# Attention and mixture-of-experts layer on 8 cores: own keys with one added, two load queues, a new order of reciprocals, and expert-weight broadcasts two at a time

## The chip, the cores and the metric

The kernel runs as one program on the 8 cores of one Trainium2 chip, four cores on each of its two dies. Each core holds 512 of the 4096 tokens as its own. The metric is the device time in microseconds of the slowest core.

## The reference, cut to what matters

```python
def attn(x, wq, wk, wv, wo, bo):               # x: (4, 1024, 128), 16 heads of 8
    q, k, v = heads(x @ wq.T), heads(x @ wk.T), heads(x @ wv.T)
    qf, kf = elu(q) + 1, elu(k) + 1             # the features
    denom = sum(qf * sum(kf over tokens)) + 1e-6
    kv = einsum('bhsd,bhse->bhde', kf, v)
    return (einsum('bhsd,bhde->bhse', qf, kv) / denom) @ wo.T + bo
def ffn(x):                                     # 8 experts, 128 -> 256 -> 128
    top 2 of x @ router.T, softmax over the two = combine weights
    y_e = gelu(x @ w1_e.T + b1_e) @ w2_e.T + b2_e
    return sum over e of combine_e * y_e
x = x + attn(layernorm(x)); x = x + ffn(layernorm(x))
```

## The kernel before

Everything is written by hand in five instruction streams, one for each engine and one for SyncE's DMA queue (SP); the order in each stream is the order of the code, and semaphores tie them together. A core keeps 512 own tokens (tiles 0 to 3 of 128) and also reads the 512 other tokens of its batch (tiles 4 to 7), since keys and values are summed over the whole sequence.

**Loads.** SP issues own tokens (`x_own_in`), other tokens (`x_other_in`), wk (`wk_in`), the other attention weights, small weights, the own tokens transposed, and w1 and w2 of the experts.

**Keys and queries.** TensorE (PE) transposes the other tokens as they come (L641), centers wk by a product with `center` (L647), and makes the other keys (L654), which VectorE (DVE) scales by the deviations afterwards (L440). Own tokens are normalized first (`xs`, GpSimd computes the deviations with `pow`), transposed (L660), copied out of PSUM by ScalarE (ACT, L335), and multiplied by the centered wk (L672) and wq (L675). Between these PE centers wq, wv and the router (L664 to L667). Matmuls on a tile of ones (`keep_busy`, L632) fill PE's time at the start. A feature elu(z)+1 is min(exp(z), 1) + max(z, 0): ACT computes an Exp and a Relu (L343 to L347), DVE joins them (L453, L464).

**Attention.** The sum over all tokens of key feature times normalized token is 8 products (L683), copied by ACT to `knT`. From it come the sum of keys (L702) and kv (L703). Denominators (L710) are inverted by DVE (L480), each reciprocal is repeated over the 8 columns of its head by ACT (`rden_rows`, L356), transposed by PE (L717) and multiplied by DVE with the query features (L487). ACT copies `w_both` (L361), the product of kv, wo and router. PE adds the residual (L679) and the attention (L730) for four token tiles; DVE and ACT normalize each (L492 to L504, L368 to L380).

**Experts.** Each expert has two tiles of 128 hidden values. A product in full accuracy is made of three with split operands (L759, L760, L763, and L794, L795, L798 on the way out). ACT applies Gelu twice for each tile (`hidden_hi` L400, the whole L401), DVE takes the difference (`hidden_lo`, L536), and PE works two experts ahead of its outputs. GpSimd (POOL) makes the split operands of w1 and w2; ACT makes two of w2's upper parts (L319).

**Combine weights.** DVE ranks the logits (L556 to L577), ACT gives a Tanh (L405), DVE the `combine` tile (L582), PE transposes it (L775), DVE halves it (L586). SP stores it to DRAM (L214) and, once it is there, loads each expert's row back to all 128 partitions, 8 loads of 256 KB, one behind the other without waits (L218). DVE multiplies each expert's output with its load (`weigh`, L593), in its stream between two `hidden_lo`. POOL adds six of the products, DVE the last two (L620, L601), and SP stores the output (L223).

Of the kernel before, what the change touches and what calls it, by code (L numbers as in the profile page):

```python
# [5 lines left out]
P = 128  # L6
# [12 lines left out]
def attention_moe_program(nc, x_tok, xT, wkT, w_attn, smalls, w1T, w2T, out, E, F):  # L19
# [21 lines left out]
    COMBINE_AT = 2  # L41
    W_PARTS = 4
    WARM = 10

    with ExitStack() as ctx:
# [3 lines left out]
        def sem(name):  # L49
# [24 lines left out]
        minus_half = sb("minus_half", [P, OWN])  # L74
        ln_eps = sb("ln_eps", [P, 1])
        unused = sb("unused", [P, 1])

        wkc = sb("wkc", [P, D])
        wqv = sb("wqv", [P, 2 * D])
# [10 lines left out]
        k_pos = sb("k_pos", [P, TILES, D])  # L90
        kf = sb("kf", [P, TILES, D])
        q_pos = sb("q_pos", [P, HW])
# [44 lines left out]
        k_own_ps, k_other_ps = bank[1], [bank[2], bank[0]]  # L137
        exp_own_ps, exp_other_ps, exp_q_ps = bank[2], [bank[3], bank[6]], bank[0]
# [16 lines left out]
            one_set consts masks wkc_ps_done wkc_done wqv_ps_done wqv_done woc_ps_done woc_done mean_rstd_done shift_done router_ps_done router_done  # L155
            stats_done moments_done var_done rstd1_done xs_act xs_dve xs_other xT_other_ps_done xT_other_done
            xsT_ps_done xsT_done k_own_ps_done k_other_ps_done q_ps_done k_other_done k_own_pos k_other_pos q_pos_done
# [43 lines left out]
        def _(sp):  # L201
            half = OWN * D
            sp.dma_start(x_sb[:, 0:OWN, :].rearrange("p j d -> p (j d)"), x_tok[:, 0:half]).then_inc(s["x_own_in"], 16)
            sp.dma_start(x_sb[:, OWN:TILES, :].rearrange("p j d -> p (j d)"), x_tok[:, half:2 * half]).then_inc(s["x_other_in"], 16)
            sp.dma_start(wk_sb[:, :], wkT).then_inc(s["wk_in"], 16)
            sp.dma_start(w_attn_sb[:, :], w_attn).then_inc(s["w_attn_in"], 16)
# [20 lines left out]
        def _(pool):  # L227
# [7 lines left out]
            g.memset(ln_eps[:, :], LN_EPS)  # L235
            g.memset(eps_spread[:, :], DEN_EPS / P)
# [51 lines left out]
            def w2_lower(n, own_upper):  # L288
                if own_upper:
                    pool.wait_ge(s["w2_in"], 16)  # L290
                    g.tensor_copy(w2_hi[:, part(n)], w2_sb[:, part(n)]).then_inc(w2_hi_done[n], 1)
# [22 lines left out]
        def _(act):  # L314
            A = nc.scalar

            def w2_upper(n):
                act.wait_ge(s["w2_in"], 16)
                A.activation(w2_hi[:, part(n)], w2_sb[:, part(n)], ACT.Copy).then_inc(w2_hi_done[n], 1)  # L319
# [4 lines left out]

            act.wait_ge(s["wkc_ps_done"], 1)
            A.activation(wkc[:, :], wkc_ps, ACT.Copy).then_inc(s["wkc_done"], 1)
# [15 lines left out]
            act.wait_ge(s["k_own_ps_done"], 1)  # L342
            A.activation(exp_own_ps[:, :], k_own_ps[:, :], ACT.Exp).then_inc(s["exp_k_own"], 1)  # L343
            A.activation(k_pos[:, 0:OWN, :].rearrange("p j d -> p (j d)"), k_own_ps[:, :], ACT.Relu).then_inc(s["k_own_pos"], 1)
            act.wait_ge(s["q_ps_done"], 1)
            A.activation(exp_q_ps[:, :], q_ps[:, :], ACT.Exp).then_inc(s["exp_q_done"], 1)
            A.activation(q_pos[:, :], q_ps[:, :], ACT.Relu).then_inc(s["q_pos_done"], 1)  # L347
# [45 lines left out]
            def gelu_hi_then_whole(i, c):  # L393
# [6 lines left out]
                A.activation(hidden_hi[:, i % SPLITS, c, :], h[:, :], ACT.Gelu, bias=smalls_sb[:, k:k + 1]).then_inc(s["hi_done"], 1)  # L400
                A.activation(h[:, :], h[:, :], ACT.Gelu, bias=smalls_sb[:, k:k + 1]).then_inc(s["gelu_done"], 1)  # L401

            gelu_hi_then_whole(0, 0)
            act.wait_ge(s["gaps_done"], 1)
            A.activation(tanh_gaps[:, :, :], gaps[:, :, :], ACT.Tanh, scale=0.5).then_inc(s["tanh_done"], 1)  # L405
            gelu_hi_then_whole(0, 1)
            for i in range(1, E):
                for c in range(FC):
                    gelu_hi_then_whole(i, c)

        @block.vector
        def _(dve):
# [18 lines left out]

            dve.wait_ge(s["shift_done"], 1)
# [9 lines left out]
            dve.wait_ge(s["wqv_ps_done"], 1)  # L442
            V.tensor_copy(wqv[:, :], wqv_ps).then_inc(s["wqv_done"], 1)
            for h in range(2):
                t = slice(2 * h, 2 * h + 2)
                dve.wait_ge(s["k_other_done"], h + 1)
                V.tensor_scalar(k_pos[:, OWN + 2 * h:OWN + 2 * h + 2, :], k_other[:, t, :], 0.0, None, ALU.max).then_inc(s["k_other_pos"], 1)
            def key_features(exp_ps, half, h, exp_done, pos_done, n, done):

                t = slice(half * OWN + 2 * h, half * OWN + 2 * h + 2)  # L450
                dve.wait_ge(s[exp_done], n)
                dve.wait_ge(s[pos_done], n)
                V.scalar_tensor_tensor(kf[:, t, :], exp_ps.rearrange("p (j d) -> p j d", d=D), 1.0,  # L453
# [410 lines left out]
```

## Time and profile before

| | us |
|---|---|
| median of 3 runs (51.2 to 51.42) | 51.34 |
| the profiled execution, device time | 51.79 |
| its span, first to last instruction, slowest core (core 7) | 50.0 |
| span of the quickest core (core 1) | 48.5 |
| PE busy in the span | 43.1 |
| ACT busy | 32.7 |
| DVE busy | 32.6 |
| POOL busy | 30.4 |

The profile shows one execution. The page and the chain of waits are those of core 7. What stands around the span is 1.8 us (51.79 less 50.0). A line L12 is line 12 of the kernel before. All starts are microseconds from the span's start of the core in question.

### The profile page before, as it was taken

The page shows a single profiled execution, that of the slowest core. Times are in us where ns is not written, and L with a number is a line of the kernel's source. Part 1 is how long each engine was busy: PE and PEld are TensorE (multiplying, and loading weights), DVE is VectorE, ACT ScalarE, POOL GpSimd, SP SyncE. Part 2 cuts the span into 40 slices and gives each one's busy share as a digit, 9 for nine tenths or more (in the row PEclk, how much of TensorE's full clock was granted, in tenths as well). Part 3 has the DMA queues.
Part 4 walks back from the last instruction along what each step waited for, and adds up shares of the span by engine and source line. Part 5 has one row for each costly group of instructions (what it writes and reads, how often), then busy time and mean ns, then how long its engine had stood idle before and what let it go on. Part 6 is the DMA issues. An engine that isn't in the chain of part 4 may idle for free.

```text
span 50.0 us, 824 instructions; the slowest of 8 cores (48.5 to 50.0 us)
## 1 busy us (share of the span) xinstructions
PE 43.1 (86%) x243; PEld 36.5 (73%) x243; DVE 32.6 (65%) x98; ACT 32.7 (65%) x66; POOL 30.4 (61%) x57
## 2 busy tenths in 40 slices
PE   2999999999999979779999999999986999997000
PEld 2999999987889967179948778788745788786000
DVE  0006974693845258779977555659079999999820
ACT  3600148559586497695799999999999959700000
POOL 5890388999999999991039980004609965964000
PEclk9999999999999999999999999999999999999975
DMA  0099799999300000000000015599999400000032
GB/s 0 20 310 284 176 262 339 354 321 354 164 0 13 7 0 0 0 0 0 0 7 9 4 33 89 75 203 175 266 290 382 184 2 0 0 0 0 0 116 94
DMA packets 2645, 5.66 MB, mean 113 GB/s; under 512 B 304, under 2 KB 976, under 8 KB 2384
## 3 DMA queue, kind: packets, MB, share of 16 engines
q1 hardware_dynamic: 2640, 5.61, 38.4%
q8 instruction: 2, 0.03, 0.3%
q14 instruction: 3, 0.02, 0.1%
HBM read 5.33 MB, written 0.28 MB: 112 GB/s over the span
## 4 chain that ended last, share of the span: by engine, by line
PE 40%; DMA 19%; DVE 18%; issue 8%; ACT 8%; SPq 1%; DVEq 0%; ACTq 0%
DMA combine_all<-combine_dram 16%; PE bank L632 12%; DVE hidden_lo L536 8%; DVE weighted_y L593 7%; PE bank L683 4%; DMA combine_dram<-combineT 3%; PE bank L710 2%; PE bank L672 2%; PE bank L759 2%; PE bank L654 2%; PE bank L675 2%; PE bank L641 2%; PE bank L679 2%; DVE acc L620 1%; ACT hidden_hi L400 1%
## 5 line engine op out<-in xcount | busy, mean ns | idle before, releaser
L400 ACT ACTIVATE hidden_hi<-bank,smalls_sb 128x512 fp32r<-128x512 f32 x16 | 12.3, 769 | 1.4 <-PE bank L763 1.4
L311 POOL TENSOR_TENSOR acc<-acc,weighted_y 128x512 f32<-128x512 f32 x6 | 7.7, 1291 | 8.0 <-DVE weighted_y L593 7.9
L536 DVE TENSOR_TENSOR hidden_lo<-bank,hidden_hi 128x512 fp32r<-128x512 f32 x16 | 10.7, 684 | 2.4 <-ACT bank L401 2.3
L401 ACT ACTIVATE bank<-bank,smalls_sb 128x512 f32<-128x512 f32 x16 | 11.9, 746 | 0.0
L759 PE MATMUL bank<-xn_hi,w_hi 128*128 128x512 f32 (+1 forms) x20 | 7.4, 371 | 1.2 <-DVE hidden_lo L536 0.6
L593 DVE SCALAR_TENSOR_TENSOR weighted_y<-bank,smalls_sb,combine_all 128x512 f32<-128x512 f32 (+1 forms) x9 | 6.1, 686 | 2.1 <-DMA combine_all<-combine_dram 2.1
L632 PE MATMUL bank<-one 128*128 128x128 f32 x30 | 6.4, 394 | 1.0 <-DVE one L415 1.0
L760 PE MATMUL bank<-xn_hi,w_lo 128*128 128x512 f32 (+1 forms) x20 | 7.0, 349 | 0.0
L763 PE MATMUL bank<-xn_lo,w_hi 128*128 128x512 f32 (+1 forms) x20 | 6.8, 348 | 0.0
L632 PEld LDWEIGHTS bank<-one 128*128 128x128 f32 x30 | 6.1, 303 | 1.0 <-DVE one L415 1.0
L794 PE MATMUL bank<-hidden_hi,w_hi 128*128 128x512 f32 (+1 forms) x18 | 6.6, 371 | 0.0
L795 PE MATMUL bank<-hidden_hi,w_lo 128*128 128x512 f32 (+1 forms) x18 | 6.6, 370 | 0.0
L759 PEld LDWEIGHTS bank<-xn_hi,w_hi 128*128 128x128 f32 x20 | 3.8, 188 | 2.3 <-DVE hidden_lo L536 1.1
L285 POOL TENSOR_TENSOR w_lo<-w_sb,w_hi 128x512 fp32r<-128x512 f32 x4 | 5.1, 1269 | 0.3
L798 PE MATMUL bank<-hidden_lo,w_hi 128*128 128x512 f32 (+1 forms) x18 | 5.2, 370 | 0.0
L293 POOL TENSOR_TENSOR w_lo<-w_sb,w_hi 128x512 fp32r<-128x512 f32 x4 | 5.1, 1286 | 0.2
L763 PEld LDWEIGHTS bank<-xn_lo,w_hi 128*128 128x128 f32 x20 | 3.7, 188 | 0.6
L760 PEld LDWEIGHTS bank<-xn_hi,w_lo 128*128 128x128 f32 x20 | 3.8, 189 | 0.4
L794 PEld LDWEIGHTS bank<-hidden_hi,w_hi 128*128 128x128 f32 x18 | 3.4, 188 | 0.7
L420 DVE BATCH_NORM_STATS2 parts<-x_sb 128x6 f32<-128x128 f32 x8 | 1.7, 280 | 3.3 <-DMA x_sb<-x_tok 3.3
L795 PEld LDWEIGHTS bank<-hidden_hi,w_lo 128*128 128x128 f32 x18 | 3.4, 188 | 0.7
L798 PEld LDWEIGHTS bank<-hidden_lo,w_hi 128*128 128x128 f32 x18 | 3.3, 189 | 0.7
(132 smaller groups left out, 76.8 us busy)
## 6 DMA issues: line engine op xcount, KB each, us to landing
combine_all<-combine_dram SPq DMA_DIRECT2D x8, 256.0 KB, 8.6
w_sb<-w1T SPq DMA_DIRECT2D x1, 1024.0 KB, 7.9
w_sb<-w2T SPq DMA_DIRECT2D x1, 1024.0 KB, 10.1
x_sb<-x_tok SPq DMA_DIRECT2D x2, 256.0 KB, 3.5
xT_sb<-xT SPq DMA_DIRECT2D x1, 256.0 KB, 5.5
out<-acc SPq DMA_DIRECT2D x2, 128.0 KB, 1.7
w_attn_sb<-w_attn SPq DMA_DIRECT2D x1, 192.0 KB, 4.0
smalls_sb<-smalls SPq DMA_DIRECT2D x1, 80.0 KB, 4.4
```

Source lines behind the costliest of these rows:

```text
L311: g.tensor_tensor(acc[:, :], acc[:, :], weighted_y[:, e, :], ALU.add).then_inc(s["added"], 1)
L400: A.activation(hidden_hi[:, i % SPLITS, c, :], h[:, :], ACT.Gelu, bias=smalls_sb[:, k:k + 1]).then_inc(s["hi_done"], 1)
L401: A.activation(h[:, :], h[:, :], ACT.Gelu, bias=smalls_sb[:, k:k + 1]).then_inc(s["gelu_done"], 1)
L536: V.tensor_tensor(hidden_lo[:, i % SPLITS, c, :], h_ps[n][:, :], hidden_hi[:, i % SPLITS, c, :].bitcast(F32), ALU.subtract)\
L593: V.scalar_tensor_tensor(weighted_y[:, e, t], y_ps[n][:, t], smalls_sb[:, B2 + e:B2 + e + 1], combine_all[:, e, t], ALU.add, ALU.mult).the ...
L632: T.matmul(spare[:, 0:P], one[:, :].broadcast_to([P, P]), one[:, :].broadcast_to([P, P]), start=True, stop=True)
L759: T.matmul(dst, w1_hi[:, chunk(i, c)], xn2_hi[:, t], start=True, stop=False)
L760: T.matmul(dst, w1_lo[:, chunk(i, c)], xn2_hi[:, t], start=False, stop=False)
L763: return T.matmul(h_ps[nth(i, c)][:, t], w1_hi[:, chunk(i, c)], xn2_lo[:, t], start=False, stop=True)
L794: T.matmul(dst, w2_hi[:, chunk(i, c)], hidden_hi[:, i % SPLITS, c, t], start=(c == 0), stop=False)
L795: T.matmul(dst, w2_lo[:, chunk(i, c)], hidden_hi[:, i % SPLITS, c, t], start=False, stop=False)
L798: last = T.matmul(dst, w2_hi[:, chunk(i, c)], hidden_lo[:, i % SPLITS, c, t], start=False, stop=(c == FC - 1))
```

## The change

**Own keys and queries.** wk and wq get one added to every centered weight (`wk_one`, and the first half of `wqv`). The kernel takes from its products z + 1 instead of z, so a feature is max(min(exp((z+1) - 1), 1), z + 1). ACT's two Relus go, its Exps get a bias tile of minus one and write to SBUF, and DVE reads the product itself from PSUM. Own keys now come in two halves, each in its bank. The other keys are as before.

**Two load queues.** The other tokens and the attention weights are issued by ACT's queue ahead of its first activation; the rest stays on SP, wk second.

**PE's order at the start.** wk is centered ahead of the transposes of the other tokens, wq, wv and router behind them, and the product of router and wo (`woc`, L700 before) behind the other keys. `keep_busy` is called with 2 instead of 3 at its last place.

**Reciprocals' order.** ACT repeats both halves of the reciprocals and then copies `w_both`. PE makes the output weights right behind the denominators and two of the four residual products later.

**Tanh and combine.** Tanh stands between the two Gelus of the first tile. DVE computes `combine`, then the second half of the accumulator's start, then halves the transposed `combine`, and only then takes the first `hidden_lo`.

**Paired broadcasts.** From the third on, an expert's load waits until the one two before has landed.

**POOL.** All of w2's split operands are made by POOL; w2's first quarter stands ahead of w1's last.

```diff
@@ SP
             sp.dma_start(x_sb[:, 0:OWN, :]..., x_tok[:, 0:half]).then_inc(s["x_own_in"], 16)
-            sp.dma_start(x_sb[:, OWN:TILES, :]..., x_tok[:, half:2 * half]).then_inc(s["x_other_in"], 16)
             sp.dma_start(wk_sb[:, :], wkT).then_inc(s["wk_in"], 16)
-            sp.dma_start(w_attn_sb[:, :], w_attn).then_inc(s["w_attn_in"], 16)
...
             for e in range(E):
+                if e >= COMBINE_LOADS:          # COMBINE_LOADS = 2
+                    sp.wait_ge(comb_in[e - COMBINE_LOADS], 16)
@@ POOL
-            for n in range(W_PARTS):
-                w1_parts(n)
-            w2_lower(0, False)
-            w2_lower(1, False)
+            w1_parts(0); w1_parts(1); w1_parts(2); w2_parts(0); w1_parts(3)
             pool.wait_ge(s["combine_done"], 1)
-            w2_lower(2, True)
-            w2_lower(3, True)
+            w2_parts(1); w2_parts(2); w2_parts(3)
@@ ACT
+            act.dma_start(x_sb[:, OWN:TILES, :]...).then_inc(s["x_other_in"], 16)
+            act.dma_start(w_attn_sb[:, :], w_attn).then_inc(s["w_attn_in"], 16)
+            A.activation(wk_one[:, :], wkc_ps, ACT.Identity, bias=one[:, :]).then_inc(s["wk_one_done"], 1)
...
-            A.activation(exp_own_ps[:, :], k_own_ps[:, :], ACT.Exp)
-            A.activation(k_pos[:, 0:OWN, :]..., k_own_ps[:, :], ACT.Relu)
+            for h in range(2):
+                act.wait_ge(s["k_own_ps_done"], h + 1)
+                A.activation(exp_own[:, cols(2 * h, 2)], k_own_ps[h][:, PAIR], ACT.Exp, bias=minus_one[:, :])
-            A.activation(exp_q_ps[:, :], q_ps[:, :], ACT.Exp)
-            A.activation(q_pos[:, :], q_ps[:, :], ACT.Relu)
+            A.activation(exp_q[:, :], q_ps[:, :], ACT.Exp, bias=minus_one[:, :])
...
             reciprocal_columns(0)
+            reciprocal_columns(1)
             act.wait_ge(s["w_ps_done"], 2)
             A.activation(w_both[:, :], w_ps, ACT.Copy)
-            reciprocal_columns(1)
-            w2_upper(0)
-            w2_upper(1)
@@ DVE
+            V.tensor_scalar(wqv[:, cols(0)], wqv_ps[:, cols(0)], 1.0, None, ALU.add)     # ahead of xs
+            V.tensor_copy(wqv[:, cols(1)], wqv_ps[:, cols(1)]).then_inc(s["wqv_done"], 1)
...
-                V.scalar_tensor_tensor(kf, exp, 1.0, k_pos, ALU.min, ALU.add)            # own keys
+                V.scalar_tensor_tensor(kf, exp_own, 1.0, k_own_ps[h], ALU.min, ALU.max)
...
-            start_of_sum(1)
             after(selected)
             dve.wait_ge(s["tanh_done"], 1)
             V.scalar_tensor_tensor(combine...).then_inc(s["combine_done"], 1)
-            lo(0, 0)
+            start_of_sum(1)
             dve.wait_ge(s["combT_ps_done"], 1)
             V.tensor_scalar(combineT[:, :], combT_ps, 0.5, None, ALU.mult)
```

PE's stream from the denominators to the attention, before. `ksum_heads` marks the denominators, `center,x_boT` a residual, `kvT_heads` the output weights, `ident,rden_rows` a half of the reciprocals, `w_both,qsT` the attention:

```order
L710 MATMUL bank<-ksum_heads,qfT 128x16 x3
L679 MATMUL bank<-center,x_boT 128x136 [waits x_boT_done]
L679 MATMUL bank<-center,x_boT 128x136
L723 MATMUL bank<-w_attn_sb,kvT_heads 128x128 [waits woc_done,kvT_done]
L724 MATMUL bank<-woc,kvT_heads 128x136
L679 MATMUL bank<-center,x_boT 128x136
L717 MATMUL bank<-ident,rden_rows 128x128 [waits rden_rows_done]
L717 MATMUL bank<-ident,rden_rows 128x128
L717 MATMUL bank<-ident,rden_rows 128x128 [waits rden_rows_done]
L717 MATMUL bank<-ident,rden_rows 128x128
L679 MATMUL bank<-center,x_boT 128x136
L730 MATMUL bank<-w_both,qsT 128x136 [waits qsT_done,w_done]
```

The same place now:

```order
L716 MATMUL bank<-ksum_heads,qfT 128x16 x3
L729 MATMUL bank<-w_attn_sb,kvT_heads 128x128 [waits woc_done,kvT_done]
L730 MATMUL bank<-woc,kvT_heads 128x136
L723 MATMUL bank<-ident,rden_rows 128x128 [waits rden_rows_done]
L723 MATMUL bank<-ident,rden_rows 128x128
L687 MATMUL bank<-center,x_boT 128x136 [waits x_boT_done]
L723 MATMUL bank<-ident,rden_rows 128x128 [waits rden_rows_done]
L723 MATMUL bank<-ident,rden_rows 128x128
L687 MATMUL bank<-center,x_boT 128x136
L736 MATMUL bank<-w_both,qsT 128x136 [waits qsT_done,w_done]
L736 MATMUL bank<-w_both,qsT 128x136
L687 MATMUL bank<-center,x_boT 128x136 x2
```

The output weights moved ahead of all residuals, and two residuals to behind the first half of the attention.

PE's stream at the start, now, from the centering of wk (`wk_sb,center`) to the first own keys (`wk_one,xsT`):

```order
L643 MATMUL bank<-wk_sb,center 128x128 [waits consts,wk_in]
L636 MATMUL bank<-one 128x128 x2
L650 MATMUL bank<-ident,x_sb 128x128 [waits x_other_in,consts]
...
L655 MATMUL bank<-w_attn_sb,center 128x128 [waits w_attn_in]
L656 MATMUL bank<-w_attn_sb,center 128x128
L658 MATMUL bank<-smalls_sb,center 128x8 [waits small_in]
L664 MATMUL bank<-wkc,xT_other 128x128 [waits xT_other_done,wkc_done]
...
L667 MATMUL bank<-center,smalls_sb 128x136 [waits router_done]
L672 MATMUL bank<-ident,xs 128x128 [waits xs_act]
...
L680 MATMUL bank<-wk_one,xsT 128x128 [waits xsT_done,k_other_done,wk_one_done]
```

Before, the two centerings with `w_attn_sb` and the one with `smalls_sb` stood between the transposes of `xs` and the own keys; nothing stands there now, and `center,smalls_sb` came in from behind the sum over the keys.

SP's queue behind the store of the combine weights, now (before, the same 8 loads with a wait at the first alone):

```order
L216 DMA combine_dram<-combineT 32x128 [waits combT_done]
L222 DMA combine_all<-combine_dram 128x512 [waits comb_stored]
L222 DMA combine_all<-combine_dram 128x512
L222 DMA combine_all<-combine_dram 128x512 [waits comb_in0]
L222 DMA combine_all<-combine_dram 128x512 [waits comb_in1]
...
L222 DMA combine_all<-combine_dram 128x512 [waits comb_in5]
```

Each of the last six loads got a wait for the landing of the load two before it.

## Rows read from the trace of the kernel before

**Rows 1.** Spans of cores: us from first to last instruction, mean granted TensorE clock.

```profile
core 2: 49.4 us, clock 0.981
core 7: 50.0 us, clock 0.980
```

**Rows 2.** Chain of waits of core 7: start us, us, what.

```profile
7.46 0.67 PE bank L632 x6
...
10.03 0.99 PE bank L672 x8
...
11.88 2.00 PE bank L683 x16
...
14.25 0.31 PE bank L700 x2
...
15.12 1.03 PE bank L710 x8
16.16 0.56 PE bank L679 x4
...
18.63 0.48 PE bank L730 x4
```

**Rows 3.** Timeline of ACT, core 7: start, us, operation, idle before and its releaser.

```profile
14.21 1.28 ACT L351 ACT_TABLE_LOAD   x1
...
16.14 0.42 ACT L356 ACTIVATE rden_rows<-rden 128x256 f32<-128x256 f32 x1 [0.43 <-DVE rden L480]
17.21 0.39 ACT L361 ACTIVATE w_both<-bank 128x264 f32<-128x264 f32 x1 [0.65 <-PE bank L724]
```

**Rows 4.** Timeline of DVE, core 7: the reciprocals, and the start of the second layer norm.

```profile
15.75 0.81 DVE L480 RECIPROCAL rden<-bank 128x32 f32<-128x32 f32 x2 [0.42 <-PE bank L710]
...
19.45 0.30 DVE L492 BATCH_NORM_STATS2 parts<-bank 128x6 f32<-128x128 f32 x1
```

**Rows 5.** Timelines of PE and ACT, core 7: matmuls that the sum names.

```profile
20.64 0.41 PE L753 MATMUL bank<-ident,xn 128*128 128x128 f32 x2
...
25.32 0.40 PE L763 MATMUL bank<-xn_lo,w_hi 128*128 128x512 f32 x1
25.82 0.29 PE L775 MATMUL bank<-ident,combine 128*32 128x128 f32 x1
```

**Rows 6.** Timeline of ACT, core 7, at the first hidden tile.

```profile
24.65 0.65 ACT L401 ACTIVATE bank<-bank,smalls_sb 128x512 f32<-128x512 f32 x1
25.22 0.23 ACT L405 ACTIVATE tanh_gaps<-gaps 128x32 f32<-128x32 f32 x1
```

**Rows 7.** Timelines of core 7 where DVE and PE wait for a load.

```profile
36.56 0.75 DVE L593 SCALAR_TENSOR_TENSOR weighted_y<-bank,smalls_sb,combine_all 128x512 f32<-128x512 f32 x1 [1.57 <-DMA combine_all<-combine_dram]
...
37.97 0.50 PE L759 MATMUL bank<-xn_hi,w_hi 128*128 128x512 f32 x1 [0.64 <-DVE hidden_lo L536]
```

**Rows 8.** Tile combine_all, cores 7 and 3: its 8 loads, us from issue to landing.

```profile
DMA to landing us min/median/max: 5.6/8.6/9.0
...
DMA to landing us min/median/max: 4.0/6.0/8.3
```

**Rows 9.** Core 3, no wait for a load: queue of SP, and DVE's last weighings.

```profile
27.55 3.65 SPq L218 DMA_DIRECT2D combine_all<-combine_dram  x8
...
43.30 1.19 DVE L593 SCALAR_TENSOR_TENSOR weighted_y<-bank,smalls_sb,combine_all 128x512 f32<-128x512 f32 x2
```

**Rows 10.** Stretches of core 7: the engines' busy time, PE's clock, DMA share, GB/s.

```profile
29.50:33.00 3.50, 3.50 (x17) 2.81 (x16) 2.10 (x4) 3.50 (x8) 0.26 (x1) 1.00 0.49 91
37.50:39.00 1.50, 1.03 (x4) 0.86 (x5) 1.50 (x3) 1.50 (x4) 1.36 (x2) 1.00 1.02 380
```

**Rows 11.** Issues of the page with their time to landing, core 1's wait for wk and its own keys.

```profile
x_sb<-x_tok SPq DMA_DIRECT2D x2, 256.0 KB, 3.5
...
6.38 0.30 PEld L647 LDWEIGHTS bank<-wk_sb,center 128*128 128x128 f32 x2 [0.28 <-DMA wk_sb<-wkT]
...
9.27 0.86 PEld L672 LDWEIGHTS bank<-wkc,xsT 128*128 128x128 f32 x7
```

More of the change, by code:

```diff
@@ L315, in _ @@
             A = nc.scalar
-            def w2_upper(n):
-                act.wait_ge(s["w2_in"], 16)
-                A.activation(w2_hi[:, part(n)], w2_sb[:, part(n)], ACT.Copy).then_inc(w2_hi_done[n], 1)
+            half = OWN * D
+            act.dma_start(x_sb[:, OWN:TILES, :].rearrange("p j d -> p (j d)"), x_tok[:, half:2 * half]).then_inc(s["x_other_in"], 16)
+            act.dma_start(w_attn_sb[:, :], w_attn).then_inc(s["w_attn_in"], 16)
+            act.wait_ge(s["wkc_ps_done"], 1)
+            A.activation(wkc[:, :], wkc_ps, ACT.Copy).then_inc(s["wkc_done"], 1)
+            act.wait_ge(s["one_set"], 1)
+            A.activation(wk_one[:, :], wkc_ps, ACT.Identity, bias=one[:, :]).then_inc(s["wk_one_done"], 1)
             for h in range(2):
@@ L400, in gelu_hi_then_whole @@
                 A.activation(hidden_hi[:, i % SPLITS, c, :], h[:, :], ACT.Gelu, bias=smalls_sb[:, k:k + 1]).then_inc(s["hi_done"], 1)
+                if i == 0 and c == 0:
+                    act.wait_ge(s["gaps_done"], 1)
+                    A.activation(tanh_gaps[:, :, :], gaps[:, :, :], ACT.Tanh, scale=0.5).then_inc(s["tanh_done"], 1)
                 A.activation(h[:, :], h[:, :], ACT.Gelu, bias=smalls_sb[:, k:k + 1]).then_inc(s["gelu_done"], 1)
[L403 to L407, printed above, removed]
+            for i in range(E):
                 for c in range(FC):
@@ L635, in _ @@
             keep_busy(WARM, bank[7])
+            pe.wait_ge(s["wk_in"], 16)
+            pe.wait_ge(s["consts"], 3)
+            T.matmul(wkc_ps, center[:, 0:D], wk_sb[:, 0:D], start=True, stop=True).then_inc(s["wkc_ps_done"], 1)
+            keep_busy(2, bank[7])
             pe.wait_ge(s["consts"], 4)
@@ L643, in _ @@
             keep_busy(2, bank[7])
-            pe.wait_ge(s["wk_in"], 16)
-            pe.wait_ge(s["consts"], 3)
-            T.matmul(wkc_ps, center[:, 0:D], wk_sb[:, 0:D], start=True, stop=True).then_inc(s["wkc_ps_done"], 1)
-            keep_busy(3, bank[7])
+            pe.wait_ge(s["w_attn_in"], 16)
+            T.matmul(wqv_ps[:, cols(0)], center[:, 0:D], w_attn_sb[:, 0:D], start=True, stop=True)
+            T.matmul(wqv_ps[:, cols(1)], center[:, 0:D], w_attn_sb[:, D:2 * D], start=True, stop=True).then_inc(s["wqv_ps_done"], 1)
+            pe.wait_ge(s["small_in"], 16)
+            T.matmul(router_ps, center[:, 0:D], smalls_sb[:, ROUTER:ROUTER + E], start=True, stop=True).then_inc(s["router_ps_done"], 1)
             pe.wait_ge(s["wkc_done"], 1)
@@ L655, in _ @@
                 last.then_inc(s["k_other_ps_done"], 1)
+            pe.wait_ge(s["router_done"], 1)
+            T.matmul(woc_ps, wo_sb, center[:, :], start=True, stop=True).then_inc(s["woc_ps_done"], 1)
             for h, scaled in enumerate(("xs_act", "xs_dve")):
@@ L661, in _ @@
                 last.then_inc(s["xsT_ps_done"], 1)
[L663 to L667 removed]
+            pe.wait_ge(s["wk_one_done"], 1)
+            pe.wait_ge(s["k_other_done"], 1)
             for h in range(2):
@@ L671, in _ @@
                 for j in pairs[h]:
-                    last = T.matmul(k_own_ps[:, cols(j)], xsT[:, cols(j)], wkc[:, :], start=True, stop=True)
-            last.then_inc(s["k_own_ps_done"], 1)
+                    last = T.matmul(k_own_ps[h][:, cols(j % 2)], xsT[:, cols(j)], wk_one[:, :], start=True, stop=True)
+                last.then_inc(s["k_own_ps_done"], 1)
             pe.wait_ge(s["wqv_done"], 1)
```

92 lines of the change are left out of this document (45 added, 47 removed).

## The prediction

> **What bounds the kernel now.** I read the spans of the cores first, then the chain of waits of the slowest core, then the timelines of the engines around each place that the change touches. Core 7 ends last, with a span of 50.0 us, and core 2 is next with 49.4 [rows 1]. The chain shows three sorts of stretch. Up to 14 us it is PE's stream, piece after piece: own keys from 10.03, then the sum over the keys from 11.88 to 13.88 [rows 2]. From there to the second layer norm it passes between PE, ACT and DVE, where each waits for a short step of another [rows 3, 4]. From 26 us on PE is busy with the experts, and the chain leaves it for the loads of the combine weights. What matters there is what PE loses: DVE waits for a load until 36.56, a `hidden_lo` behind it is late, and PE idles 0.64 us before it starts at 37.97 [rows 7]. Core 3, whose loads come earlier [rows 8], has no such wait. So the time is PE's order at the start, a relay in the middle, and PE again, with one stall that the loads make.
>
> **Start: PE's order and the keys.** The Relus that go from ACT and the shorter Exps lie beside the sum over the keys, where PE runs 2.00 us without a gap [rows 2]; the two Exps that stay are ready before it needs them. I cost them at nothing, and the cover is that PE stretch. What counts is PE's work ahead of the own keys. It gains the product for `woc`, 0.31, and loses one call of keep_busy of the three that take 0.67, so 0.22 [rows 2]. Before, the centering of wq, wv and router ran while ACT copied the transposed own tokens. Now nothing lies there, and PE waits for a copy of half a bank, 0.42 by the row of that shape [rows 3], less the 0.22 in which it still transposes the other half (two passes of 0.11), about 0.25 with the hand-overs. Sum: 0.31 - 0.22 + 0.25 = +0.34. Bounds: 0 if DVE's and ACT's other work had been the wait, and +1.1 on a core where wk comes late, since everything on PE now stands behind wk. Core 1 shows that wait: its centering of wk starts at 6.38, on the landing, and its own keys at 9.27 [rows 11]. Now 28 passes of 0.11 to 0.12, `woc` and the copy lie between, 3.3 + 0.3 + 0.4, so its own keys would start at 10.4, 1.1 later. I take +0.35: SP issues wk one place earlier, and the slowest core does not show that wait.
>
> The second queue takes about one issue off wk's time in SP. ACT's two issues and its first table load end long before its first copy, so they are hidden. In the trace all of this data passes through the core's DMA engines, which are 0.49 to 1.02 busy in the stretches shown [rows 10]. The Trainium skill (DMA: Bandwidth & Descriptors, Issuing engines are not separate DMA queues) says that DMAs of several issuing engines run on the same 16 DMA engines and interleave, so that the second queue saves issue time only; by it own tokens, which now share the engines with the other tokens, could land up to one load's data later. That result is a rival below.
>
> **Middle: the relay.** Behind the sum over the keys PE runs `woc`, 0.31 from 14.25 [rows 2], while ACT has copied knT by 14.21 [rows 3]. Without it the sum of keys starts some 0.2 earlier. DVE's copy of `woc` also goes from in front of `ksum_heads`, another 0.1 or so. I take -0.34, bounds 0.2 and 0.4. The cover below it holds: ACT's table load starts with that copy at 14.21 and takes 1.28, and a first use of 0.2 follows, so ACT is free 1.5 us later; the first `rden_rows` starts at 16.14, 0.43 after ACT fell idle [rows 3]. So 0.34 fits, and little more would.
>
> Denominators end at 15.12 + 1.03 = 16.15, call it E; a residual is half of the 0.56 behind them, 0.28; and a pass of 128 or 136 columns is 0.12, an eighth of 0.99 [rows 2]. DVE's two reciprocals end at 16.56 = E+0.4 [rows 4]. Before, ACT's order was half 0, then `w_both` at 17.21, which waited for PE's residuals and output weights, then half 1 [rows 3]. Now, step by step: output weights E to E+0.47; half 1 of `rden_rows` E+0.44 to E+0.8; `w_both` to E+1.2. PE: transposes of half 0 to E+0.7, a residual of 0.28 to E+0.97, transposes of half 1 to E+1.2, a residual to E+1.47, attention 0 to E+1.7, two residuals to E+2.27, attention 1 to E+2.5. Before, the attention ran in one block and ended at 18.63 + 0.48 = 19.11, E+2.95 [rows 2]. DVE's statistics of the second half then start 0.15 after their product, at E+2.55. Before they started at 19.45, E+3.3, because DVE still did the first half [rows 4]. The rest (aggregate, reciprocal, scale, transpose) takes from 19.45 to 20.64 as before [rows 4, 5]. So the transposes of the normalized tokens start at E+3.75 instead of E+4.5: -0.7. Bounds 0.45 (attention 1 alone) and 0.75.
>
> **Tanh and the combine weights.** Tanh stood behind the whole Gelu and started at 25.22; that Gelu started at 24.65 [rows 6]. It moves 0.57 up and `combine` with it. PE waited for `combine` before its transpose: the product at 25.32 takes 0.23 until the next can start, and the transpose starts at 25.82 [rows 5]. This gap of 0.27 closes: -0.28. The store and the loads start 0.42 earlier, 0.14 more than PE's stream. The whole Gelu is later by the Tanh, at most 0.23 [rows 6], and its difference on DVE stands behind `combineT`; PE uses it only behind four products of expert 0 and all of expert 2's, so both cost nothing. POOL takes over two casts of w2; expert 0's quarter comes earlier than before in its stream, and the others are asked for from expert 2's output on: nothing.
>
> **The loads in pairs.** This is the unknown. In core 3 the first load is issued at 27.55 and the weighing of expert 6 starts at 43.30, at 15.75 behind it [rows 9]; with the 0.14 above, 15.9. Loads 0, 2, 4, 6 now form a chain, each issued when the one before has landed, so four landings must fit into 15.9: up to 4.0 us each costs nothing, and above it the end moves by four times the excess. The first load took 4.0 in core 3 and 5.6 in core 7 [rows 8]. A load of the same size of own tokens took 3.5 [rows 11]. Four of 3.5 are 14.0, no cost, and 1.9 spare. Four of 5.6 are 22.4, +6.5. I take 4.05, next to core 3's 4.0, so four are 16.2: +0.3. My reason is that in core 7 the loads behind the first take 8.6 in the median and 9.0 at most [rows 8]: they share the engines with up to seven others, and with two in flight this sharing goes. With it goes PE's idle time of 0.64 in core 7 [rows 7].
>
> **Sum.** For core 7: +0.35 - 0.34 - 0.70 - 0.28 - 0.64 = -1.6, span 48.4. For core 2, without the stall: 49.4 - 0.97 = 48.4. Both then take the +0.3: slowest core 48.7, 1.3 less than 50.0. The profiled execution was 51.79, so it becomes 50.5. It is 0.45 above the median of 51.34, and part of that may be core 7's stall, so I take 1.15 off the median: **50.2 us**.
>
> **Rivals.**
> *A, the pairs are too slow (slower).* The place is the queue of SP, and the price four landings. Against 15.9 and a gain of 1.6 without it, it decides from (15.9 + 1.6) / 4 = 4.4 us a landing. For it speaks the rate: core 7's engines moved 91 GB/s at a share of 0.49 while the first loads were due, and 380 at 1.02 when the last were [rows 10], as if many rows must be in flight for a good rate. All 128 partitions read the same 2 KB. At 5.0 a landing it costs 4.1, so 51.34 - 1.6 + 4.1 = 53.8; at 5.6 56.2. Against it speak core 3's 4.0 and the later landings of core 7. The weighings of experts 6 and 7 would wait for DMA. The Trainium skill (DMA: Bandwidth & Descriptors, Latency and other measured facts) says that HBM is reached in 0.2 us on average and 2 us at high load, and that a lighter load makes the fixed cost smaller. By it landings become shorter with two in flight, and this rival falls; the 91 GB/s at a low share do not look like a high load.
> *B, the start eats the gain.* Everything on PE waits for wk, and own tokens share the engines. If wk lands as late as in core 1 [rows 11], the own keys move by 1.1 instead of 0.35 and the rest gains 1.3: 51.34 - 0.2 - 0.2 = 50.9, to 51.2 if own tokens are late too. The second queue then doesn't do what it is named for. The page's rule of interleaving gives the same.
> *C, all goes better.* Loads in pairs land in 3.5, PE's start is neutral: 51.34 - 1.95 = 49.4.
>
> **How the numbers follow.** Forecast 0.35, B 0.19, C 0.12, A (landings above 4.4) 0.34. Of the forecast 0.01 lies within 0.5%, which is about what a measurement of this kernel can tell from no change; of B 0.05; of A 0.03. Faster by over 0.5%: 0.34 + 0.14 + 0.12 = 0.60. Within: 0.09. Slower: 0.31. The likeliest case's own range is 49.6 to 50.9. The range for 8 in 10 leaves out the quickest few per cent and A from 5.0 a landing on: 49.3 to 53.6.
>
> **What would show it.** Right: the first own-key product near 10.3 in core 7; transposes of normalized tokens about 0.7 us closer to the end of the denominators; no gap at the transpose of `combine`; landings near 4 us, and no wait of DVE for a load after expert 1. Wrong: landings above 4.4 with DVE waiting at experts 4 to 7 (A); wk's centering on a landing after 6 us (B); ACT's table load as the releaser of `rden_rows`, which would halve the first middle term; or a `hidden_lo` of the first expert late on DVE, with PE waiting for it.

## The result, and the profile after

| | before | after |
|---|---|---|
| median, us | 51.34 (51.2 to 51.42) | 53.48 (53.25 to 55.68) |
| ratio, 95% interval | | 1.0405 [1.0353, 1.0456] |
| profiled execution / its span | 51.79 / 50.0 | 53.25 / 51.5 |

The changed kernel is 4% slower. The prediction said faster, 50.2 us; the time lies in its range of 49.3 to 53.6, the direction does not. Ratios are of executions that no slower clock on one die disturbs; a kernel that had one such execution or none is told by its times alone.

Spans of cores, changed kernel, the answer to [rows 1]:

```profile
core 0: 51.5 us, clock 0.967
...
core 5: 48.2 us, clock 0.989
...
core 7: 51.5 us, clock 0.998
```

Core 5 became quicker than any core before (48.2 against 48.5), three others 1.5 us slower than the slowest before. So the gains exist, and something else strikes some of the cores. PE's timeline in core 0, the page's core, answers to [rows 2, 5]:

```profile
7.40 0.49 PE L643 MATMUL bank<-wk_sb,center 128*128 128x128 f32 x2 [2.01 <-DMA wk_sb<-wkT]
...
9.62 0.63 PE L655 MATMUL bank<-w_attn_sb,center 128*128 128x128 f32 x2
10.04 0.63 PE L656 MATMUL bank<-w_attn_sb,center 128*128 128x128 f32 x2
...
13.43 1.13 PE L680 MATMUL bank<-wk_one,xsT 128*128 128x128 f32 x8 [0.35 <-ACT xsT L343]
...
17.57 0.39 PE L708 MATMUL bank<-ones,knT 128*128 128x16 f32 x2
...
20.85 0.70 PE L736 MATMUL bank<-w_both,qsT 128*128 128x136 f32 x4
21.39 0.63 PE L687 MATMUL bank<-center,x_boT 128*128 128x136 f32 x4
21.85 0.63 PE L736 MATMUL bank<-w_both,qsT 128*128 128x136 f32 x4
...
23.40 0.41 PE L759 MATMUL bank<-ident,xn 128*128 128x128 f32 x2
...
28.08 0.39 PE L769 MATMUL bank<-xn_lo,w_hi 128*128 128x512 f32 x1
28.31 0.27 PE L781 MATMUL bank<-ident,combine 128*32 128x128 f32 x1
```

PE waits 2.01 us for wk, and the own keys start at 13.43, where they started at 9.88 in core 7 before (10.03 in its chain, [rows 2]). The chain of waits of core 0 leads back from there to the load of wk:

```profile
1.23 6.13 DMA wk_sb<-wkT
...
15.41 1.78 PE bank L691 x16
```

And in a stretch of the same core, behind that wait (columns as in [rows 10]; the third number from the end is the granted clock):

```profile
7.00:8.50 1.50, 1.10 (x9) 1.10 (x10) 1.43 (x11) 0.54 (x2) 0.05 (x1) 0.98 1.07 337
8.50:11.50 3.00, 3.00 (x16) 3.00 (x15) 2.01 (x14) 1.65 (x4) 2.66 (x6) 0.50 0.96 336
```

For 3 us PE has a granted clock of 0.50, the 1.2 GHz level, after 2 us of idleness. The two centerings with `w_attn_sb` start 0.42 apart in core 0, where they were 0.23 apart before (9.29 and 9.52 in core 7).

Not every core goes this way. Core 3 waited 2.08 us for wk and fell to the lower level like core 0; core 4 waited 2.13 us and stayed at 1.00. Core 7 waited only 0.56 us, and its granted clock reads 1.00 in every stretch from 5.00 to 13.50, yet its passes start 0.21 us apart up to 10.38, and 0.12 apart behind that. PE of cores 4 and 7:

```profile
7.74 0.49 PE L643 MATMUL bank<-wk_sb,center 128*128 128x128 f32 x2 [2.13 <-DMA wk_sb<-wkT]
...
12.14 1.13 PE L680 MATMUL bank<-wk_one,xsT 128*128 128x128 f32 x8 [0.35 <-ACT xsT L343]
```

```profile
6.17 0.79 PE L643 MATMUL bank<-wk_sb,center 128*128 128x128 f32 x2 [0.56 <-DMA wk_sb<-wkT]
...
9.32 0.63 PE L655 MATMUL bank<-w_attn_sb,center 128*128 128x128 f32 x2
9.74 0.64 PE L656 MATMUL bank<-w_attn_sb,center 128*128 128x128 f32 x2
...
10.38 1.14 PE L664 MATMUL bank<-wkc,xT_other 128*128 128x128 f32 x8
...
12.54 1.13 PE L680 MATMUL bank<-wk_one,xsT 128*128 128x128 f32 x8 [0.24 <-DVE k_other L450]
```

From wk's centering to the own keys core 4 takes 4.40 us, core 0 6.03 and core 7 6.37. The issues of the page, core 0 (KB, us to landing), with [rows 11] in mind, where own and other tokens took 3.5:

```profile
x_sb<-x_tok ACTq DMA_DIRECT2D x1, 256.0 KB, 6.2
x_sb<-x_tok SPq DMA_DIRECT2D x1, 256.0 KB, 6.1
```

In core 5, the quickest, the same two took 3.8 and 3.6, in core 7 3.8 and 3.4. The loads of the expert weights, cores 0 and 7, answer to [rows 8]:

```profile
DMA to landing us min/median/max: 3.0/3.4/3.7
...
DMA to landing us min/median/max: 3.2/3.8/5.6
```

Two at a time they land in 3.4 us in core 0, where core 7 before took 8.6, and core 0 has no wait for them. Core 7 has a late one, at the last expert:

```profile
46.86 0.48 DVE L596 SCALAR_TENSOR_TENSOR weighted_y<-bank,smalls_sb,combine_all 128x256 f32<-128x256 f32 x1 [0.75 <-DMA combine_all<-combine_dram]
```

**The balance**, slowest core before (7) against slowest after (0), by stages: own keys +3.55 (9.88 to 13.43); own keys to the sum of keys -0.38 (4.52 to 4.14); from there to the transposes of normalized tokens -0.41 (6.24 to 5.83); from there to the first load of weights -0.42 (7.36 to 6.94); from there to the store of the output -0.77 (19.00 to 18.23); the rest -0.07. Sum +1.5, the spans' 50.0 to 51.5. Behind the start the stages come to -2.05 (my terms there to -1.66), though the second of them gained less than forecast, -0.41 where I had -0.70. The start took 3.55.

### The profile page after: what moved, and what is told of

It is laid out like the page before. It is cut to its first block, busy times and chain, and to the rows that moved or that the text cites. A ratio compares the mean times of both kernels' runs of the same rounds, so it can differ in the third digit from the quotient of the medians.

```text
span 51.5 us, 821 instructions; the slowest of 8 cores (48.2 to 51.5 us)
## 1 busy us (share of the span) xinstructions
PE 43.5 (84%) x241; PEld 37.1 (72%) x241; DVE 32.9 (64%) x99; ACT 31.6 (61%) x64; POOL 31.8 (62%) x60
## 4 chain that ended last, share of the span: by engine, by line
PE 35%; ACT 33%; DMA 12%; DVE 8%; issue 5%; ACTq 1%; SPq 1%; DVEq 0%
ACT hidden_hi L406 19%; DMA wk_sb<-wkT 12%; ACT bank L410 12%; DVE weighted_y L596 4%; PE bank L691 3%; PE bank L664 3%; PE bank L636 3%; PE bank L680 2%; PE bank L736 2%; PE bank L716 2%; PE bank L765 2%; PE bank L687 2%; PE bank L683 2%; PE bank L753 2%; DVE hidden_lo L540 1%
## 5 line engine op out<-in xcount | busy, mean ns | idle before, releaser
L406 ACT ACTIVATE hidden_hi<-bank,smalls_sb 128x512 fp32r<-128x512 f32 x16 | 12.8, 803 | 0.8 <-PE bank L769 0.8
L410 ACT ACTIVATE bank<-bank,smalls_sb 128x512 f32<-128x512 f32 x16 | 12.5, 781 | 0.0
L268 POOL TENSOR_TENSOR rstd<-var_eps,minus_half 128x4 f32<-128x4 f32 x2 | 2.1, 1030 | 4.6 <-DVE var_eps L433 4.6
L295 POOL CAST w_hi<-w_sb 128x512 fp32r<-128x512 f32 x4 | 2.5, 614 | 3.4 <-DVE combine L585 3.4
```

## Experiments

**1. The queues, each way.** `one_queue` is the changed kernel with all first loads on SP in the old order; `one_queue_wk` has wk second. `before_two_queues` is the kernel before with the two queues alone.

```diff
# before_two_queues
-            sp.dma_start(x_sb[:, OWN:TILES, :]...); sp.dma_start(w_attn_sb[:, :], w_attn)
+            act.dma_start(x_sb[:, OWN:TILES, :]...); act.dma_start(w_attn_sb[:, :], w_attn)
```

> The changed kernel with one part undone: all eight first loads are issued by SP again, in the order of the kernel before (own tokens, other tokens, wk, attention weights, ...). Theory Q (the two load queues make the first loads land late, at 6.1 to 6.9 us instead of 3.4 to 4.2, and PE then idles and falls to the slower clock level): own keys start near 9.7 instead of 12 to 13.4 in the slowest cores, and with the middle's gain of 0.8 and combine's of 0.4 kept, the time is 50.0 to 50.4 us. Rival O (PE's new order, with wk's centering ahead of everything, makes the start late, the queue does not matter): own keys stay behind 11.5 and the time is 52.5 to 53.5.

> As the changed kernel, but SP issues all loads alone, in the order own tokens, wk, other tokens, attention weights, ... (wk one place earlier than before, since PE now centers it first). Theory Q: like the single queue in the old order, 50.0 to 50.4, with wk's centering up to 0.3 earlier and the transposes of the other tokens up to 0.5 later. Rival O: 52.5 to 53.5. A third reading, that wk ahead of the other tokens is itself what hurts, would give 50.8 or more here beside 50.2 in the old order.

> The kernel before with one part of the change alone: ACT issues the other tokens and the attention weights, SP the rest. Theory Q: own tokens land at 6 us or later, their statistics and the own keys come 2 to 3 us later, time 53.5 to 54.5. Rival O: 51.2 to 51.5, as before, since PE's order is the old one.

Measured: `one_queue` 52.70, ratio to before 1.0232 [1.0162, 1.0303]; `one_queue_wk` 54.15 (52.30 to 54.53); `before_two_queues` 52.61, 1.0219 [1.0126, 1.0313]. The second queue alone costs 1.1 us in the kernel before, less than my 2 to 3, and its removal gives back only 0.8. Neither run with a single queue came near the 50.0 to 50.4 that I expected. Timelines of DVE and PE, `before_two_queues`, core 0:

```profile
6.40 0.87 DVE L422 BATCH_NORM_STATS2 parts<-x_sb 128x6 f32<-128x128 f32 x4 [5.48 <-DMA x_sb<-x_tok]
```

```profile
6.70 0.63 PE L643 MATMUL bank<-ident,x_sb 128*128 128x128 f32 x4 [1.51 <-DMA x_sb<-x_tok]
...
10.55 0.65 PE L662 MATMUL bank<-ident,xs 128*128 128x128 f32 x4 [0.99 <-ACT xs L332]
...
11.63 1.14 PE L674 MATMUL bank<-wkc,xsT 128*128 128x128 f32 x8
```

The statistics start at 6.40; in the kernel before they start at 3.48 to 4.22 in all cores. The own keys start at 11.63, 1.75 later than in its slowest core. So theory Q is right for the late landing, but it is not the whole: in `one_queue` own keys still start at 11.03 to 11.09 in three cores, on a wk at 6.6 to 6.7, and its slowest core loses again at the end. That core's queue:

```profile
28.07 15.40 SPq L224 DMA_DIRECT2D combine_all<-combine_dram  x8
47.98 1.19 SPq L229 DMA_DIRECT2D out<-acc  x2
```

From the first load to the store it takes 19.9 us, where core 1 of the same run, without a wait, takes 18.2. In `one_queue_wk` wk's centering starts early in every core (4.75 to 5.41), and its slow cores, 2 and 7, lose at the last experts too. Two more causes had to be looked for.

**2. The pairs.** `before_pairs` is the kernel before with the pairs alone; `changed_no_pairs` and `one_queue_no_pairs` have `COMBINE_LOADS = 8`.

```diff
             for e in range(E):
+                if e >= COMBINE_LOADS:
+                    sp.wait_ge(comb_in[e - COMBINE_LOADS], 16)
```

> The kernel before with one part of the change alone: from the third on, each load of an expert's weights waits for the landing of the load two before it. If pairs land in 3.0 to 3.8 us as in the changed kernel, core 7's wait of 1.57 us at expert 1 and PE's idle 0.64 go, and nothing else changes: 50.9 to 51.2. If the pairs alone cost something that the changed kernel hides (loads of experts 6 and 7 late): 51.5 or more.

> The changed kernel with the pairs alone undone: all eight loads of the expert weights are issued without waits between them; the two load queues stay. Theory S (cores that start late and at different times land a pair in 3.0 to 3.7 us, so the pairs cost nothing here, while they cost in the single-queue kernel, where the cores run in step and a landing takes up to 6 us): no change against the changed kernel, 53.0 to 53.7. Rival P (the pairs cost the same everywhere): 0.5 or more less, 52.3 to 52.8.

> The changed kernel with the load queue and the pairs both undone; PE's order at the start, the keys with one added, the reciprocals' order and the early Tanh stay. In the run with the queue alone undone, core 5 went from its first load of weights (28.07) to the store of the output (47.98) in 19.9 us, where 18.1 is what cores without a wait take. Theory S+Q: that 1.8 goes, 52.7 - 1.8 = 50.9, range 50.5 to 51.2. Rival: the slowness lies in PE's new start (own keys at 9.7 to 11.1 instead of 9.2 to 9.9) and only 0.5 comes back: 52.0 or more.

Measured: `before_pairs` 1.0087 [1.0032, 1.0143], with times from 51.79 up to 56.57; my expectation of a gain was wrong. `changed_no_pairs` 1.0342 [1.0263, 1.0420], its two quickest times 53.25 and 53.49, so no cost of the pairs shows in the changed kernel (theory S); the intervals of the two kernels overlap, and a few tenths of a microsecond are not excluded. `one_queue_no_pairs` 53.49 (51.91 to 56.09), not 50.9, and its quickest execution lies above my range too: in its profile wk landed just before 7.60 in one core with a single queue, PE had waited 2.67 us and fell to the lower level, and own keys came at 13.56. That pointed at PE's order.

**3. PE's order, and the clock.** `before_wk_first` is the kernel before with wk's centering and its copy ahead of the other tokens' transposes. `changed_busy_start` is the changed kernel with `WARM = 20`. `changed_wk_later` is the changed kernel, queues and pairs kept, with the centering behind the transposes again.

```diff
# before_wk_first, PE (ACT's copy of wkc likewise)
             keep_busy(WARM, bank[7])
+            pe.wait_ge(s["wk_in"], 16)
+            T.matmul(wkc_ps, center[:, 0:D], wk_sb[:, 0:D], ...)
+            keep_busy(3, bank[7])
             pe.wait_ge(s["x_other_in"], 16)
...                                              # transposes
-            (the three lines above stood here)
```

> The kernel before with one part of the change alone: PE centers wk, and ACT copies it, ahead of the transposes of the other tokens; SP issues all loads in the old order, wk third. Theory O (wk lands between 5 and 7.6 us, the other tokens earlier; before, PE transposed them while it waited, and now everything stands behind wk, in some cores long enough for the lower clock level): own keys at 9.2 to 13.4 depending on the core, slowest core 0.8 to 2.5 later, time 52.2 to 53.8. Rival: wk lands in time in all cores and the order costs nothing, 51.2 to 51.6.

> The changed kernel with 20 instead of 10 matmuls on a tile of ones at its beginning, which keeps PE busy until about 7.6 us, past the latest landing of wk (7.4 to 7.7). Theory K (PE's idle time of 2 us ahead of wk's centering makes the granted clock fall to the lower level, and the passes behind it take 0.43 instead of 0.22 us until about 11.5): no lower level at the start, passes of 0.22 throughout, own keys at 12.2 to 12.6 in all cores instead of 13.4 in the latest, time 52.0 to 52.7. Rival W (only the wait itself counts, or the level falls for another reason): own keys stay at 13.4 in the latest cores and the time is 53.3 to 53.8.

> The changed kernel with its two load queues and its pairs, but PE centers wk behind the transposes of the other tokens again, and ACT copies it there (PE also waits for the copy of wk with one added, 0.2). Theory B (both parts of the start count, the late landing through the second queue and the new order behind wk): the late cores still wait for other tokens and wk until 6.5 to 7.7, so the transposes hide little of it and own keys come at 12.5 to 13.4; 52.8 to 53.6. Rival O (the order alone makes the loss): own keys at 10.5 to 11.5 and 51.3 to 52.2.

`before_wk_first` took 53.30 (52.09 to 54.00), where the kernel before, timed beside it, took 50.86 to 51.76. PE in its slowest core, 4:

```profile
7.13 0.49 PE L639 MATMUL bank<-wk_sb,center 128*128 128x128 f32 x2 [1.99 <-DMA wk_sb<-wkT]
...
8.30 1.06 PE L646 MATMUL bank<-ident,x_sb 128*128 128x128 f32 x4
...
12.56 1.14 PE L672 MATMUL bank<-wkc,xsT 128*128 128x128 f32 x8
```

wk is issued third on the only queue and landed 5.4 us after its issue in this core (3.4 to 3.5 in cores 0 and 7); in the kernel before the same wait is filled by transposes and seen by nobody. Behind the wait of 1.99 us the granted clock of this core is 0.50 from 8.0 to 11.0. Theory O holds for the start. `changed_busy_start`, PE of core 0:

```profile
8.35 0.39 PE L643 MATMUL bank<-wk_sb,center 128*128 128x128 f32 x2
...
9.02 0.60 PE L650 MATMUL bank<-ident,x_sb 128*128 128x128 f32 x4
...
12.64 1.13 PE L680 MATMUL bank<-wk_one,xsT 128*128 128x128 f32 x8 [0.35 <-ACT xsT L343]
```

Kept busy, PE stays at the full level, and wk's centering to the own keys takes 4.29 or 4.30 us in all eight cores; in the changed kernel it was 6.03 in core 0, and 4.40 to 6.37 over the cores. So the lower level costs core 0 1.74, and theory K is right that a PE kept busy does not fall. That the length of the wait alone decides is not shown, as core 4 of the changed kernel waited 2.13 us at full clock. Theory K's time did not come: 55.59 (53.38 to 57.62), the profiled execution 53.38. All cores now start their loads of weights within 1.2 us of each other (28.42 to 29.58), and the pairs are late again. DVE of its slowest core, 6:

```profile
39.72 0.75 DVE L596 SCALAR_TENSOR_TENSOR weighted_y<-bank,smalls_sb,combine_all 128x512 f32<-128x512 f32 x1 [1.00 <-DMA combine_all<-combine_dram]
...
47.06 0.48 DVE L596 SCALAR_TENSOR_TENSOR weighted_y<-bank,smalls_sb,combine_all 128x256 f32<-128x256 f32 x1 [1.08 <-DMA combine_all<-combine_dram]
```

`changed_wk_later` took 52.40, 1.0213 [1.0140, 1.0286]: putting the order back brings 1.1 of the changed kernel's loss, between my two expectations. What its slowest core, 1, still shows is the second queue, with own tokens in 5.4 us:

```profile
6.51 1.09 PE L645 MATMUL bank<-ident,x_sb 128*128 128x128 f32 x4 [0.90 <-DMA x_sb<-x_tok]
...
8.24 0.63 PE L651 MATMUL bank<-wk_sb,center 128*128 128x128 f32 x2
...
12.42 0.79 PE L681 MATMUL bank<-wk_one,xsT 128*128 128x128 f32 x5 [0.35 <-ACT xsT L343]
```

**4. The parts that gain, without the start.** `mended` is the kernel before with the reciprocals' order, Tanh between the Gelus with `combine` first, and w2's splits on POOL; the product for `woc` goes behind the one for kv. `mended_four` and `mended_two` limit the loads in flight to four and two. `mended_four_w_attn` puts the attention weights alone on ACT's queue, and `mended_four_keys` has the keys and queries with one added.

```diff
# mended, PE (its middle and the Tanh as in the change)
-            T.matmul(woc_ps, wo_sb, center[:, :], ...)
             T.matmul(ksum_ps, knT[:, :], ones[:, 0:NH], ...)
             T.matmul(kvT_ps, wqv[:, cols(1)], knT[:, :], ...)
+            T.matmul(woc_ps, wo_sb, center[:, :], ...)
```

> The kernel before (its start, its single queue, its keys and its eight loads without waits) with three parts of the change: the reciprocals' order, Tanh between the first two Gelus with combine ahead of the accumulator's start, all splits of w2 on POOL. The product for woc, which the change put at the start, goes behind the product for kv instead, where PE waits 0.3 us for the sums of keys. By the pieces measured in the changed kernel: -0.3 for woc, -0.44 for the reciprocals, -0.42 for combine, so 51.4 - 1.15 = 50.2, range 50.0 to 50.5. Rival: the earlier end of attention and the waits of VectorE for the first loads of weights (up to 1.6 us in the kernel before) meet, and 0.3 to 0.6 of it is lost: 50.6 to 50.9.

> As the run before it, with at most four loads of the expert weights in flight instead of eight: each from the fifth on waits for the one four before it. If eight in flight delay the first two loads by sharing, four bring them 0.5 to 1 us earlier, and VectorE's waits at experts 0 and 1 shrink: 0.1 to 0.4 less than without the limit. If a landing takes 5 to 6 us in step with the other cores, two rounds of it fit easily in 16 us, so the last expert has no wait as it has with pairs. Rival: any limit costs, 0.3 more than without.

> The mended kernel with pairs, two loads of expert weights in flight (beside four, 50.5, and eight, 50.8 in the runs so far). Theory S (with all cores in step a pair takes up to 6 us, and four such landings in a chain end after PE is through): VectorE waits 0.7 to 1.3 us at the last experts in several cores, 0.4 to 1.2 more than four in flight, 50.9 to 51.7. Rival: pairs and fours cost the same and the loss in the kernel before with pairs was from elsewhere: 50.3 to 50.7.

> The mended kernel with four loads in flight, and only the attention weights issued by ACT's queue; own tokens, other tokens, wk and the rest stay on SP. Theory Q1 (the second queue hurts because what it issues shares the engines with the own tokens at the same time, whatever it is): own tokens land 0.5 to 1 later in some cores, time 50.8 to 51.5. Theory Q2 (the attention weights are needed late and are 192 KB; they take the place that the other tokens had, but the load that PE and VectorE wait for first, own tokens, is hit only by half as much as with the other tokens in front): 50.4 to 50.8. If issuing on a second queue is of use at all, wk lands 0.4 earlier and it is 50.0 to 50.4.

> The mended kernel with four loads in flight, and with the change's own keys and queries (one added, one maximum, Relus gone, exponentials in SBUF). The prediction cost this part at nothing. Theory N: it stays at nothing, since PE's stretch of 2 us over the sum of keys hides it, 50.3 to 50.6, and own keys to the sum over keys takes 1.83 us as in both kernels. Rival: the copy of wk with one added, on ACT ahead of the scaled own tokens and with PE waiting for it before the other keys, costs 0.2 to 0.4: 50.7 to 50.9; or the shorter ACT and DVE work ahead of knT gives 0.1 to 0.2.

> The same kernel as mended_four, timed once more with more rounds, beside the two above on one chip: 50.4 to 50.6, 1.5 to 2 per cent under the kernel before.

| kernel | median, us | ratio to before |
|---|---|---|
| mended (eight in flight) | 50.90 | 0.9803 [0.9708, 0.9898] |
| mended_four | 50.47 | 0.9778 [0.9718, 0.9837] |
| mended_four_again | 50.35 | 0.9817 [0.9767, 0.9866] |
| mended_four_keys | 50.39 | 0.9810 [0.9749, 0.9870] |
| mended_two | 53.73 (51.83 to 55.50) | |
| mended_four_w_attn | 52.38 | 1.0234 [1.0184, 1.0285] |

`mended` came out at its rival's 50.9: DVE waits for the first loads, up to 1.34 us in its profile (core 2), and takes back part of the gain. Four in flight give some 0.4 of it back by the medians, as the theory had it; the intervals of the two ratios overlap. `mended_four` beats both kernels and is 1.8 to 2.2% under the one before. With pairs in the same kernel DVE waits again, and even the quickest execution, 51.83, lies 1.1 above the slowest of `mended_four` (50.70); the page and DVE's timeline of core 2, `mended_two`:

```profile
PEclk9999999999999999999999999999999999995555
```

```profile
36.51 0.75 DVE L589 SCALAR_TENSOR_TENSOR weighted_y<-bank,smalls_sb,combine_all 128x512 f32<-128x512 f32 x1 [1.85 <-DMA combine_all<-combine_dram]
...
46.02 0.75 DVE L589 SCALAR_TENSOR_TENSOR weighted_y<-bank,smalls_sb,combine_all 128x512 f32<-128x512 f32 x1 [1.11 <-DMA combine_all<-combine_dram]
47.43 0.48 DVE L589 SCALAR_TENSOR_TENSOR weighted_y<-bank,smalls_sb,combine_all 128x256 f32<-128x256 f32 x1 [0.66 <-DMA combine_all<-combine_dram]
```

PE's clock is full until PE is done, so this core's 52.0 us come from the loads, 4.9 us of waiting in five places. Its loads take 3.8/4.8/6.4 us (least, median, most). With four in flight core 3 has:

```profile
DMA to landing us min/median/max: 3.6/4.8/5.3
```

A landing takes as long in this core's median, but two rounds of it suffice where pairs need four: its DVE has no wait. In other cores of this run the medians reach 6.6 and the longest landing 7.2, and still only cores 4 and 5 had a wait, 0.59 and 0.38. `mended_four_w_attn`, core 7: own tokens, which are first on SP, start their statistics late, and PE's own keys come 2.36 later than with one queue (9.63):

```profile
5.78 0.87 DVE L418 BATCH_NORM_STATS2 parts<-x_sb 128x6 f32<-128x128 f32 x4 [4.86 <-DMA x_sb<-x_tok]
```

```profile
8.31 0.63 PE L645 MATMUL bank<-wk_sb,center 128*128 128x128 f32 x2
...
11.99 1.14 PE L670 MATMUL bank<-wkc,xsT 128*128 128x128 f32 x8
```

So 192 KB that are needed later, issued at the same moment from another queue, are enough. That was theory Q1, and stronger than I gave it (52.38 against 50.8 to 51.5).

## Why the prediction was wrong

**The start: this step failed.** I priced it at +0.35 with a bound of +1.1 for a late wk; the slowest core lost 3.55. In parts, from the runs: wk's centering starts 0.33 later than in core 7 before (7.07 to 7.40); behind it stood 2.81 us up to the own keys, now 4.29 at full clock (+1.48), as the other tokens' transposes moved from ahead of it to behind it; and the lower level adds 1.74. The mechanism of rival B was right (core 0's centering starts on a landing after 6 us), but it was given 50.9 to 51.2 and 0.19, for two reasons. I read what wk's wait costs from core 1 [rows 11], 0.28 us, and took its landing as fixed, though the second queue was about to change it. And I let PE idle without asking what that does to its clock. "SP issues wk one place earlier" was true and did not help: the issue moved up 0.47 us (1.70 to 1.23), the landing went from 3.5 to 6.1 us. The Trainium skill (DMA: Bandwidth & Descriptors, Issuing engines are not separate DMA queues) has the rule of interleaving on the same 16 engines that I made rival B; by that rule the own tokens come later by up to another load's data, and the trace agrees in core 0, with 6.1 and 6.2 us for the two halves, but not in cores 1, 5 and 7, where own tokens landed in 3.4 to 3.6.

**The cover of the early keys** was costed at nothing. In sum this held (50.39 beside 50.35), but as two terms: from wk's centering to the own keys it is 3.05 instead of 2.81, for the second copy of wk, and from the sum over keys to the sum of keys 2.32 instead of 2.53 us (core 0 of both). The 2.00 us that I called free of gaps hid 0.2 of waiting, by its place for the own features; the chain now has 1.78 for the same 16 passes.

**The middle's first term**, -0.34: -0.38, of which `woc` is -0.16 (2.69 to 2.53 in `mended_four_again`) and the shorter keys the rest.

**The middle's second term**, -0.70, was mis-sized: -0.41 in the balance, -0.45 counted from E. With E the end of the denominators (18.32 + 1.04 = 19.36 in core 0), attention 0 starts at E+1.49, as forecast at E+1.47, but takes 0.54 where I had 0.23. I read the 0.48 of [rows 2] as four tiles; "x4" is two tiles of two passes each, so the 19.11 that I took for the end of the whole attention before was the end of its first half. Attention 1 so starts at E+2.49 instead of E+2.27, and the transposes at E+4.04 instead of E+3.75. ACT ran as forecast, both halves on the reciprocals and not on its table load:

```profile
19.34 0.86 ACT L364 ACTIVATE rden_rows<-rden 128x256 f32<-128x256 f32 x2 [0.31 <-DVE rden L484]
20.11 0.37 ACT L370 ACTIVATE w_both<-bank 128x264 f32<-128x264 f32 x1
```

**Tanh and combine** were right: no gap at L781, loads 0.42 earlier. **The stall** of core 7 (-0.64) went, -0.77 in the balance, which has the pairs in it.

**The pairs**, +0.3: in the changed kernel nothing in core 0 and 0.75 us of waiting at core 7's last expert, so rival A is false there. It came true in runs whose cores load at nearly the same time. Its price, four landings in a chain, is what `mended_two` shows: in core 2 load 0 is issued at 26.68 and expert 6 is weighed at 46.02, 4.8 us a landing. The kernel before shows it too: my two terms for the loads come to -0.64 + 0.3, a gain of 0.3, and `before_pairs` is slower by 0.9%, some 0.4 us. A single value for a landing was the fault, as the cores of one run, `mended_two`, have medians from 3.1 to 4.8. The Trainium skill (DMA: Bandwidth & Descriptors, Latency and other measured facts) has shorter fixed costs at a lighter load. The trace agrees on the direction (medians of 3.4 after 8.6, the longest 6.7 in `before_pairs` after 9.0), but the rival did not fall with it, as four landings in a chain still came to 4.8 each.

**Open.** Why the pairs land late when the cores are in step is argued, not isolated: the first loads start within 0.6 us of each other in `mended_two` (26.34 to 26.95) and 3.3 apart in the changed kernel (27.01 to 30.34), and neighbours were late together (2 and 3, 6 and 7). No run shifted the cores on purpose. Also open is why a second queue delays some cores and not others, and why PE slows behind a wait in some cores and not in others: core 4 kept full clock after 2.13 us, and core 7's passes came at half the pace after 0.56 us with a granted clock of 1.00.

## What to carry to other kernels

Loads that a kernel waits for first belong alone at the head of one queue; here a second queue let later data in beside them, and own tokens landed later in five of eight cores (in 4.4 to 6.1 us, where the cores before took 2.7 to 3.4). Put nothing that depends on a late, small load in front of work that is ready: its wait is paid in full, and on PE it can cost clock as well. Where loads are limited in flight, count the rounds against the slowest landing of any core, not the median: four in flight kept the gain here and two did not.

## What I had not expected of the hardware

In cores 0 and 3 of the changed kernel a wait of 2 us was followed by 3 us at a granted clock of 0.50, which cost core 0 1.74 us more; core 4 waited as long and lost no clock. 192 KB on a second queue made first loads of 256 KB land in 5.1 instead of 3.7 us (core 7). Broadcasts of the same 256 KB took 5.6/8.6/9.0 us (least, median, most) with eight in flight (core 7 before), 3.6/4.8/5.3 with four (core 3 of `mended_four`; up to 7.2 in its core 4), and 3.0/3.4/3.7 with two (core 0 of the changed kernel; up to 6.7 in core 7 of `before_pairs`).
